# A selective scan in which TensorE makes half of the inputs and GpSimd most of the products

### What does this kernel compute?

```python
def step(h, inp):
    dt_t, B_t, C_t, x_t = inp
    h = jnp.exp(dt_t[:, :, None] * A) * h + (dt_t * x_t)[:, :, None] * B_t[:, None, :]
    y_t = jnp.einsum('ben,bn->be', h, C_t)
    return (h, y_t)
...
y = ys.transpose(1, 0, 2) + xr * D
```

### What was edited?

Of the 16 states, the odd ones get their inputs from TensorE: once per group it turns dt x in eight blocks of 128x128 into p_c, ScalarE copies that to SBUF, and for each odd state eight float32 matmuls of 128x128 multiply a turned block by a diagonal block that holds 128 values of B. ScalarE makes these diagonals once per chunk, 64 activations of 128x128, from B turned by TensorE. The result lies in PSUM, in one of two buffers which the decays of the even states use too; the decays of the odd states lie in SBUF. GpSimd makes the inputs of the eight even states and the products of ten states, VectorE those of six. Products overwrite the scan's result, which has seven buffers. The output copy and x have one buffer each. The diff, without declarations of semaphores and without the part of SyncE:

```diff
-POOL_STATES = (1, 3, 6, 8, 11, 13)
+BY_TENSOR = tuple(range(1, NST, 2))
+BY_GPSIMD = tuple(range(0, NST, 2))
+VECTOR_STATES = (2, 3, 6, 10, 12, 14)
+POOL_STATES = tuple(n for n in range(NST) if n not in VECTOR_STATES)
 HALF = 64
+BLOCKS = CK // 128
...
-        ND, NU, NH, NY = 2, 5, 6, 5
-        LEAD = NU - 1
-        NP = len(POOL_STATES)
+        NS, NI, ND, NH = 2, 3, 2, 7
+        NT_S, NP_S = len(BY_TENSOR), len(BY_GPSIMD)
         CHUNKS = SEQ * NC
         GROUPS = CHUNKS * EB
         UNITS = GROUPS * NST
         CARRIES = EB * NST
 
+
+
+        TURN_X, TURN_B = 12, 6
+        TURN_B_IN = EB - 2
+        Y_AT = 4
...
-        sel = sb("sel", [128, NST, HALF], BF16)
-        b_row = sb("b_row", [128, NST, CK])
-        c_row = sb("c_row", [128, NP, CK])
-        inp = sb("inp", [128, NU, CK])
+        sel = sb("sel", [128, len(VECTOR_STATES), HALF], BF16)
+        b_row = sb("b_row", [128, NP_S, CK])
+        diag_b = sb("diag_b", [128, NT_S, CK])
+        dtx_t = sb("dtx_t", [128, 2, CK])
+        b_t = sb("b_t", [128, BLOCKS, NST])
+        inp = sb("inp", [128, NI, CK])
+        decay = sb("decay", [128, ND, CK])
+        carry = sb("carry", [128, CARRIES])
         hid = sb("hid", [128, NH, CK])
-        hc = sb("hc", [128, NY, CK])
-        y_sb = sb("y_sb", [128, 2, 2, TT])
-        carry = sb("carry", [128, CARRIES])
-        p_decay = ctx.enter_context(nc.psum_tensor("b_p_decay", [128, ND, CK], FP32))
+        c_row = sb("c_row", [128, len(POOL_STATES), CK])
+        y_sb = sb("y_sb", [128, 2, TT])
+        p_op = ctx.enter_context(nc.psum_tensor("b_p_op", [128, NS, CK], FP32))
         p_c = ctx.enter_context(nc.psum_tensor("b_p_c", [128, CK], FP32))
         p_y = ctx.enter_context(nc.psum_tensor("b_p_y", [128, 2, TT], FP32))
...
+        def build_step(c, k):
+
+            return 2 * k - 3 if c == 0 else (c * EB - 1) * NST + 3 + 13 * k // 5
+
+        builds = {build_step(c, k): (c, k) for c in range(CHUNKS) for k in range(NT_S)}
+
+        def built(c, k):
+            return (c * NT_S + k + 1) * 2
...
-                if n == 0:
+                if n == BY_GPSIMD[0]:
                     pool.wait_ge(s[f"dtx{g % 2}"], (g // 2 + 1) * 16)
+                i = BY_GPSIMD.index(n)
                 if g % EB == 0:
-                    pool.wait_ge(b_loaded[n], (chunk_of(u) + 1) * 16)
-                wait(pool, "scan", u - NU + 1)
-                pool.tensor_tensor(inp[:, u % NU, :], dtx[:, g % 2, :], b_row[:, n, :], ALU.mult).then_inc(s["input"], 1)
+                    pool.wait_ge(b_loaded[i], (chunk_of(u) + 1) * 16)
+                turn = gpsimd_turn[u]
+                if turn >= NI:
+                    pool.wait_ge(s["scan"], u - 2 * NI + 1)
+                pool.tensor_tensor(inp[:, turn % NI, :], dtx[:, g % 2, :], b_row[:, i, :], ALU.mult
+                                   ).then_inc(s["input_pool"], 1)
 
             def product(u):
                 g, n = u // NST, u % NST
                 i = POOL_STATES.index(n)
                 if g % EB == 0:
                     pool.wait_ge(c_loaded[i], (chunk_of(u) + 1) * 16)
-                if pool_turn[u] == 0:
-                    inputs_of_tiles(pool, inputs_stored, NT)
-                pool.wait_ge(s["scan"], u + 1)
-                if u >= NY:
-                    pool.wait_ge(s["summed"], sum_turn[u - NY] + 1)
-                pool.tensor_tensor(hc[:, u % NY, :], hid[:, u % NH, :], c_row[:, i, :], ALU.mult
-                                   ).then_inc(s["product_pool"], 1)
-
-            for u in range(UNITS + LEAD):
-                if u < UNITS:
-                    make_input(u)
-                if u >= LEAD and by_pool(u - LEAD):
-                    product(u - LEAD)
+                pool.wait_ge(s["carried"], u + 1)
+                h = hid[:, u % NH, :]
+                pool.tensor_tensor(h, h, c_row[:, i, :], ALU.mult).then_inc(s["product_pool"], 1)
+
+            for u in range(-4, UNITS + 1):
+                if u + 4 < UNITS and not by_tensor(u + 4):
+                    make_input(u + 4)
+                if u >= 1 and by_pool(u - 1):
+                    product(u - 1)
...
+            def turned_b(c):
+                act.wait_ge(s["b_turn"], c + 1)
+                src = p_y[:, 0, :] if c == 0 else p_c
+                act.activation(b_t[:, :, :], src[:, 0:BLOCKS * NST].rearrange("p (b n) -> p b n", n=NST), ACT.Copy
+                               ).then_inc(s["b_t"], 1)
+
+            def turned_x(g):
+                act.wait_ge(s["x_turn"], g + 1)
+                act.activation(dtx_t[:, g % 2, :], p_c[:, :], ACT.Copy).then_inc(s["dtx_t"], 1)
+
+            def make_diagonals(c, k, part):
+                n = BY_TENSOR[k]
+                if k == 0 and part == 0:
+                    act.wait_ge(s["b_t"], c + 1)
+                    if c == 0:
+                        act.wait_ge(s["ident"], 1)
+                if c and part == 0:
+                    act.wait_ge(s["input_pe"], tensor_turn[(c * EB - 1) * NST + n] + 1)
+                for b in range(part * BLOCKS // 2, (part + 1) * BLOCKS // 2):
+                    ins = act.activation(diag_b[:, k, block_of(b)], ident[:, :], ACT.Copy, scale=b_t[:, b, n:n + 1])
+                ins.then_inc(s["diag_b"], 1)
+
             def make_decay(u):
                 g, n = u // NST, u % NST
                 if n == 0:
                     act.wait_ge(s[f"dt{g % 2}"], (g // 2 + 1) * 16)
-                wait(act, "scan", u - ND + 1)
-                act.activation(p_decay[:, u % ND, :], dt[:, g % 2, :], ACT.Exp, scale=a_neg[:, g % EB, n:n + 1]
-                               ).then_inc(s["decay"], 1)
+                if by_tensor(u):
+                    wait(act, "scan", u - 2 * ND + 1)
+                    out = decay[:, tensor_turn[u] % ND, :]
+                else:
+                    wait(act, "scan", u - NS + 1)
+                    out = p_op[:, u % NS, :]
+                act.activation(out, dt[:, g % 2, :], ACT.Exp, scale=a_neg[:, g % EB, n:n + 1]).then_inc(s["decay"], 1)
 
             def keep_state(u):
                 act.wait_ge(s["scan"], u + 1)
@@ -763,49 +820,62 @@
 
             def y_out(g):
                 act.wait_ge(s["summed"], (g + 1) * NST)
-                if g >= 2:
-                    act.wait_ge(y_stored, (g - 1) * Y_EACH)
-                act.activation(y_sb[:, g % 2, :, :], p_y[:, :, :], ACT.Copy).then_inc(s["y_out"], 1)
-
-            for u in range(UNITS + 4):
-                if u < UNITS:
-                    make_decay(u)
-                if 0 <= u - ND < UNITS:
-                    keep_state(u - ND)
-                if u % NST == 3 and u >= NST:
-                    y_out(u // NST - 1)
+                if g >= 1:
+                    act.wait_ge(y_stored, g * Y_EACH)
+                act.activation(y_sb[:, :, :], p_y[:, :, :], ACT.Copy).then_inc(s["y_out"], 1)
+
+            turned_b(0)
+            turned_x(0)
+            for u in range(-3, UNITS + Y_AT + 1):
+                g, n = u // NST, u % NST
+                for part_of in range(2):
+                    if u - part_of in builds:
+                        c, k = builds[u - part_of]
+                        make_diagonals(c, k, part_of)
+                if 0 <= u - 1 < UNITS:
+                    keep_state(u - 1)
+                if 0 <= u + 1 < UNITS and not by_tensor(u + 1):
+                    make_decay(u + 1)
+                if 0 <= u + 2 < UNITS and by_tensor(u + 2):
+                    make_decay(u + 2)
+                if n == Y_AT and g >= 1:
+                    y_out(g - 1)
+                if n == TURN_X and 0 <= g < GROUPS - 1:
+                    turned_x(g + 1)
+                if n == TURN_B - 1 and 0 <= g < GROUPS - EB and g % EB == TURN_B_IN:
+                    turned_b(g // EB + 1)
...
             def scan(u):
                 dve.wait_ge(s["decay"], u + 1)
-                dve.wait_ge(s["input"], u + 1)
-                wait(dve, "carried", u - NH + 1)
                 if u >= NH:
-                    wait_product(dve, u - NH)
+                    dve.wait_ge(s["summed"], u - NH + 1)
                 start = 0.0 if chunk_of(u) % NC == 0 else carry[:, u % CARRIES:u % CARRIES + 1]
-                dve.tensor_tensor_scan(hid[:, u % NH, :], p_decay[:, u % ND, :], inp[:, u % NU, :], start,
-                                       ALU.mult, ALU.add).then_inc(s["scan"], 1)
+                if by_tensor(u):
+                    dve.wait_ge(s["input_pe"], tensor_turn[u] + 1)
+                    rate, add = decay[:, tensor_turn[u] % ND, :], p_op[:, u % NS, :]
+                else:
+                    dve.wait_ge(s["input_pool"], gpsimd_turn[u] + 1)
+                    rate, add = p_op[:, u % NS, :], inp[:, gpsimd_turn[u] % NI, :]
+                dve.tensor_tensor_scan(hid[:, u % NH, :], rate, add, start, ALU.mult, ALU.add).then_inc(s["scan"], 1)
 
             def product(u):
-                if u == 0:
-                    inputs_of_tiles(dve, inputs_stored, NT)
```

(190 more changed lines are left out.)

### What did one profiled run look like?

How to read it: one execution, slowest core, us unless ns; L and a number is a source line. 1 busy time by engine, 2 the same in 40 slices (tenths; PEclk the granted TensorE clock), 3 DMA queues, 4 the chain that set the end, 5 groups by cost and what they waited for, 6 DMA issues and landing times. The chain is left out here.

```text
span 2773.8 us, 25677 instructions; the slowest of 8 cores (2751.7 to 2773.8 us)
## 1 busy us (share of the span) xinstructions
PE 1975.3 (71%) x8934; PEld 760.2 (27%) x8934; DVE 2013.9 (73%) x1658; ACT 1071.9 (39%) x1403; POOL 1508.9 (54%) x722
## 2 busy tenths in 40 slices
PE   7864326666666666666666657583999999999998
PEld 3321101111111111111111112341443333357776
DVE  2897979999999999999999955794356665214443
ACT  3755644443444443444443411001114445324443
POOL 0388549999999999999999940042220000000000
PEclk9987655666565666565666669796679999869999
DMA  2234495633526171716344046964000000000000
GB/s 68 96 129 146 148 261 143 157 103 111 141 70 167 54 206 35 205 50 158 102 115 136 16 136 190 177 78 39 0 1 1 1 1 1 0 0 1 7 7 12
DMA packets 118093, 240.65 MB, mean 87 GB/s; under 512 B 44128, under 2 KB 49296, under 8 KB 117584
## 3 DMA queue, kind: packets, MB, share of 16 engines
q1 hardware_dynamic: 117968, 239.03, 33.1%
HBM read 167.98 MB, written 71.01 MB: 86 GB/s over the span
## 5 line engine op out<-in xcount | busy, mean ns | idle before, releaser
L721 POOL TENSOR_TENSOR b_inp<-ahead_room,b_b_row 128x1024 f32<-128x1024 f32 x384 | 895.8, 2371 | 13.2 <-DMA b_b_row<-row_scratch 13.2
L845 PE MATMUL b_p_y<-b_hc,kept_ident 64*64 64x512 f32 x3072 | 664.2, 952 | 255.3 <-POOL b_hc L733 255.3
L756 ACT ACTIVATE b_p_decay<-ahead_room,ahead_a_neg 128x1024 f32<-128x1024 f32 x384 | 429.3, 1118 | 691.9 <-DVE b_hid L797 691.9
L797 DVE TENSOR_TENSOR_SCAN b_hid<-b_p_decay,b_carry,b_inp 128x1024 f32<-128x1024 f32 x288 | 667.9, 2340 | 35.5 <-ACT b_p_decay L756 26.0
L733 POOL TENSOR_TENSOR b_hc<-b_hid,b_c_row 128x1024 f32<-128x1024 f32 x144 | 340.8, 2367 | 0.0
L807 DVE TENSOR_TENSOR b_hc<-b_hid,b_p_c 128x1024 f32<-128x1024 f32 x240 | 287.3, 1197 | 28.0 <-issue 24.2
L828 PE MATMUL b_p_c<-ahead_c_split,b_sel 48*64 48x512 bf16 x960 | 139.6, 566 | 224.9 <-DVE b_hc L807 194.6
L845 PEld LDWEIGHTS b_p_y<-b_hc,kept_ident 64*64 64x64 f32 x3072 | 143.3, 192 | 552.4 <-POOL b_hc L733 455.0
L797 DVE TENSOR_TENSOR_SCAN b_hid<-b_p_decay,b_inp 128x1024 f32<-128x1024 f32 x96 | 217.1, 2280 | 29.2 <-ACT b_p_decay L756 14.3
L1556 DVE TENSOR_REDUCE g_part_max<-g_p_s 128x1 f32<-128x1024 f32 x128 | 155.3, 1221 | 97.8 <-PE g_p_s L1663 96.8
L1912 DVE TENSOR_REDUCE h_part_max<-h_p_s 128x1 f32<-128x1024 f32 x64 | 78.4, 1224 | 179.2 <-PE h_p_s L2018 179.2
(11 more groups left out here) (210 smaller groups left out, 2748.8 us busy)
## 6 DMA issues: line engine op xcount, KB each, us to landing
b_b_row<-row_scratch SPq DMA_DIRECT2D x128, 512.0 KB, 8.5
b_c_row<-row_scratch SPq DMA_DIRECT2D x48, 512.0 KB, 6.6
xs_scratch<-a_xs SPq DMA_DIRECT2D x16, 768.0 KB, 5.9
dt_scratch<-a_dt SPq DMA_DIRECT2D x16, 768.0 KB, 6.2
dtx_scratch<-a_dtx SPq DMA_DIRECT2D x16, 768.0 KB, 6.9
ahead_room<-dt_scratch SPq DMA_DIRECT2D x24, 512.0 KB, 4.3
ahead_room<-dtx_scratch SPq DMA_DIRECT2D x24, 512.0 KB, 6.2
ahead_room<-xs_scratch SPq DMA_DIRECT2D x24, 512.0 KB, 7.0
```

What stands on the lines that cost most here:

```text
L721: pool.tensor_tensor(inp[:, u % NU, :], dtx[:, g % 2, :], b_row[:, n, :], ALU.mult).then_inc(s["input"], 1)
L756: act.activation(p_decay[:, u % ND, :], dt[:, g % 2, :], ACT.Exp, scale=a_neg[:, g % EB, n:n + 1]).then_inc(s["decay"], 1)
L797: dve.tensor_tensor_scan(hid[:, u % NH, :], p_decay[:, u % ND, :], inp[:, u % NU, :], start, ALU.mult, ALU.add).then_inc(s["scan"], 1)
L845: mm = pe.matmul(p_y[half(j), i, :], ident[half(i), half(i)], hc[half(i), u % NY, m * TT:(m + 1) * TT], start=False, stop=last)
```

### What were the times without the change?

| | before |
|---|---|
| median of 3 runs | 2770.17 us (2764.72 to 2785.61) |
| profiled execution, own time | 2775.69 us |
| profiled execution, span of the slowest core | 2773.8 us |
| spans of the 8 cores | 2751.7 to 2773.8 us |
| VectorE busy | 2013.9 us (73%) |
| TensorE matmuls busy | 1975.3 us (71%) |
| GpSimd busy | 1508.9 us (54%) |
| ScalarE busy | 1071.9 us (39%) |

### Did it help?

Faster: a run takes 6.3% less time than it did.

The kernel after takes 2595.08 us (median of 5 runs, 2592.59 to 2647.3) beside 2765.35 us for the one before on the same chip. The ratio is 0.9371, 95% interval 0.9332 to 0.941: about 170 us less. Ratios here leave out executions in which the cores of one die ran slower than the others. The forecast was 2695 us, 2625 to 2810 us: right in direction, less than half of the gain, and 30 us outside its range.

The account below looks back on a forecast made before the run. GpSimd bounded the scan at 51.5 us a group; afterwards VectorE's 44.4 us plus about 3 us for handovers gave 47.7 us. Saving 3.1 x 24 = 75 us of 2770 gave 2695 us, range 2625 to 2810 us.

Parts of the forecast that it names:

- GpSimd bounds the stage before: In the scan, GpSimd's 16 inputs and 6 products make 51.5 us a group; it is busy for 300.00 of 300 us.
- VectorE becomes the floor: In the scan after the change, VectorE's 44.4 us a group exceeds GpSimd's 42.3 us; 154 us could go.
- The floor of 44.4 us: VectorE's time per group of the scan: 37.2 us for 16 scans plus 7.2 us for six products.
- About 3 us a group for the handover of the PSUM buffer, the turn (transpose) of dt x and the single buffer p_c: Allowance added to VectorE's 44.4 us per scan group, giving 47.7 us; the turn meant is the one through ScalarE.
- the 47.7 us that the forecast goes on with: Forecast time per scan group after the change, against 50.8 us before; saves 3.1 us in each of 24 groups.
- The condition named in the forecast: In the scan, a TensorE input of 2.1 us must fit into one VectorE scan of 2.3 us.
- TensorE's work of 39 us at the full clock: Per scan group: about 20 us of old work, 16.8 us of inputs, 2.1 us for the turn of dt x.
- The clock as the way to slower: Gaps hold TensorE's clock near 0.72; 54 us a group set the pace, 2847 us total; slower by over 1%: 0.22.
- 24 equal groups: The scan stage as 24 groups of 16 states, 50.8 us each, every one saving 3.1 us: 75 us.

### Why was the prediction right in direction and wrong in size?

The main cause of the measured outcome, in one sentence: GpSimd alone set the pace of the scan before (busy for 1065.3 of 1065.3 us in the last seven chunks), and with 18 instead of 22 operations a group it no longer does, so that VectorE's own 16 scans and 6 products, packed without gaps (898.0 of 902.2 us busy), set it at 42.96 us a group in place of 50.73; 21 groups of that are 163 of 170 us.

- **GpSimd bounds the stage before: right.** In the last seven chunks it did not wait once. The old kernel with all of TensorE's sums done twice ran at a clock of 0.94 instead of 0.63 and took as long (ratio 0.9981, interval 0.9942 to 1.0021), so TensorE and its clock did not hold it back.
- **VectorE becomes the floor: right.** With only the inputs moved to TensorE and ten products left on VectorE, a group took 47.58 us with VectorE busy for 99% of it, so four products more on VectorE cost 4.62 us; in the kernel after, the record behind a product starts 1.11 us after it, and the one behind a scan 2.26 us.
- **The floor of 44.4 us: 1.6 us too high.** The sum took the durations of the records, 2.33 and 1.20 us. In a full queue the next record begins 0.07 to 0.09 us before the last one ends, so the sum is 16 x 2.26 + 6 x 1.11 = 42.8 us. The Trainium skill (VectorE: DVE Perf Modes, The DRAIN you can't avoid) says that the next operation does not start until the pipeline is empty, and adds that one that is not held starts earlier; the overlap of the records here fits the second, and the measured spacing decides.
- **About 3 us a group for the handover of the PSUM buffer, the turn (transpose) of dt x and the single buffer p_c: the step that failed.** It was a guess with no row behind it; 44.4 plus 3 is 47.4, so the 47.7 us that the forecast goes on with hold 3.3 us, 0.3 x 24 = 7 us in all. VectorE stood still for 4.2 us in 21 groups, 0.2 us a group. The condition named in the forecast, that an input must fit into one scan, was the right one, but its price is nearly nothing. In a row of the kernel after, 2.02 us of matmuls with 0.14 us before and 0.15 us behind them, 2.31 us, stand against 2.17 us from the end of one scan to the earliest start of the scan after the next: 0.14 us too long. Only at three of the eight inputs is the window that narrow; at the others one or two products of VectorE widen it by 1.11 us each. With inputs of 2.50 and 2.94 us the group grew by 1.75 and 4.2 us, though TensorE still stood idle for 15% and 12%. For p_c VectorE waited in none of the 21 groups, and no scan waited behind the turn.
- **TensorE's work of 39 us at the full clock: 4 us too high.** It is busy for 34.6 us a group. The inputs were right (16.6 of 16.8 us), but the turn of dt x takes 8 records and 1.04 us, not 16 and 2.1 us, and the 20 us of old work still held ten spreads of a C row where six are left, 1.6 us at 0.41 us each; the rest is not traced to a term. The Trainium skill (TensorE: Matmul & The Clock Gate, Terms) calls the transpose mode four times faster for float32; here eight blocks of 128x128 take 1.04 us as transposes and 2.02 us as matmuls, a factor of two, and the measurement decides.
- **The clock as the way to slower: it did not come.** It was granted at 1.00 from the second chunk on. (The 2847 us given for that way lay above the stated range.) In the kernel before, the same sum of 64x64 matmuls took 1.98 us at a granted clock of 0.50 and 1.07 us at 1.00. The Trainium skill (TensorE: Matmul & The Clock Gate, What's actually happening) has a table of two levels, 1.2 and 2.4 GHz; these two durations agree with it, and so the mean of 0.63 over the stage before is read as a mixture. Outside the scan another value occurs: 0.81 from 2090 to 2220 us in the profile after. That this kernel needs the full clock is argued, not shown: no run here held it down. The longer inputs tell the price of being slower: an input of 2.94 us already costs 4.2 us a group, and at half the clock it would take 4 us, an estimate of twice 2.02 us.
- **24 equal groups: only 21.** The first chunk, three groups, gained 0.8 us instead of the 9 forecast. In it GpSimd waits 20.8 us for its first C row and VectorE 14.3 us for an input behind that; no run loaded the row earlier.

In sum: 75 us forecast, plus 21 x (47.7 - 42.96) = 99 us (some 66 for the allowance, the rest for the floor), minus 8 us for the first chunk, plus 6 us outside the scan, is 172 us; 170 were measured.

### What carries over to other kernels?

Take a floor from the start-to-start spacing of neighbouring records in a full queue, not from their durations, and check a handover by its window (work plus signals against the time until the buffer's next reader) before giving it an allowance. An engine with 15% idle time can still set the pace if its work must fall into a window, so look for the narrowest one. A change that relieves one engine is worth the distance to the next engine's sum and no more: here the first half of it brought 3.15 us a group, and only the rebalancing of the products the other 4.6 us.

### What did the runs show of the hardware?

In this scan the granted clock of TensorE was higher where TensorE had more to do: 0.63 with 31.8 us of busy time in 50.7 us (the kernel before), 0.94 with the sums done twice (35.7 us in 50.8 us; a record of the sums lasts 643 ns there on average, in place of 952 ns), 1.00 with 34.6 us in 43.0 us (the kernel after). The same eight matmul records of one sum in the kernel before, at a granted clock of 0.50 and of 1.00:

```profile
805.85 1.98 PE L845 MATMUL b_p_y<-b_hc,kept_ident 64*64 64x512 f32 x8 [1.01 <-POOL b_hc L733]
...
818.44 1.07 PE L845 MATMUL b_p_y<-b_hc,kept_ident 64*64 64x512 f32 x8
```

So the stage that looked 63% busy at a clock of 0.63 had far more room than its busy share told: the sums went from 664.2 to 374.5 us of busy time with the same matmuls.
